# An FFN weight in two float32r parts in place of three bfloat16 parts, its rows widened by ScalarE

### Which function is being tuned?

```python
def ref(x, q_weight, k_weight, v_weight, w_weight, u_weight, styles):   # H = 256, 16 heads of 16
    x = layernorm(x * s1)
    q, k, v = project(x) * demodulation                 # v also times s2
    out = softmax(q @ k.T / 4) @ v
    return (out @ w_weight.T) * w_dc + (v_flat @ u_weight.T) * u_dc

def ffn(x, weight, bias, delta_w, delta_act):
    x_q = mxfp4_pseudo_quant(x, delta_act)              # blocks of 32: scale * (a 4-bit float)
    w_q = mxfp4_pseudo_quant(weight, delta_w)           # the scale of a block is any float32
    return einsum('bsd,od->bso', x_q, w_q) + bias

return x + ffn(ref(x, ...), ...)
```

### What was edited?

The weight is held as two float32r parts (rounded, and the remainder) where it was three bfloat16 parts, so `ffn_rows` issues 8 matmuls in place of 12 for a unit. Both operands then have to be float32r: a new buffer `e_rows` (the memory of `select`, which is done with by then) takes the turned rows, widened by an ACT copy. That copy stands in ACT's program ahead of the exponentials of step g, where g + 3 is the step of the FFN. It waits for the transposing DMA of its unit, and, `e_rows` being a single buffer, for the FFN of the unit before. DVE's split of the weight goes from four operations to two.

```diff
--- before.py
+++ after.py
@@ -155,7 +155,7 @@
         ww_T = sb("ww_T", [P, B, C, H], F32)
         style_sq = ww_T[:].rearrange("p b c o -> p (b c o)").rearrange("p (b h) -> p b h", b=B)
         w_skip = sb("w_skip", [P, B, C, H], F32)
-        ffn_w3 = sb("ffn_w3", [P, 3, C, H], BF16)
+        ffn_w2 = sb("ffn_w2", [P, 2, C, H], F32R)
         styles = sb("styles", [P, B, 2 * H], F32)
         style_cols = sb("style_cols", [P, B, C], F32)
         v_sb = sb("v_sb", [P, PAIRS, KT, P], F32)
@@ -202,6 +202,8 @@
 
 
         E_BUFS = 2
+
+        e_rows = select[:].rearrange("p m a n -> p (m a n)")
         e_val = ffn_tmp[:, 0:2, :]
         e_magic = ffn_tmp[:, 2:4, :]
         e_fp4 = late[:, 0:2 * BANK].rearrange("p (a n) -> p a n", a=2)
@@ -258,6 +260,7 @@
         quant_ready = sem("quant_ready")
         last_quantised = sem("last_quantised")
         turned = [sem(f"turned{i}") for i in range(2)]
+        rows_widened = sem("rows_widened")
         late_cond = sem("late_cond")
         late_turned = sem("late_turned")
         late_copied = sem("late_copied")
@@ -399,7 +402,7 @@
             def turn_rows(u):
                 sp.wait_ge(quant_ready, u + 1)
                 if u >= 2:
-                    sp.wait_ge(spare_full, spare["ffn", u - 2] + 1)
+                    sp.wait_ge(rows_widened, u - 1)
                 sp.dma_start_transpose(e_qT[:, u % 2, :].rearrange("p (a n) -> p a n", n=P), e_q[:, u % 2, :]).then_inc(turned[u % 2], 16)
 
             def store_out(u):
@@ -599,7 +602,15 @@
             for i in range(2):
                 square_styles(1, i)
 
+            def widen_rows(u):
+                act.wait_ge(turned[u % 2], 16 * (u // 2 + 1))
+                if u > 0:
+                    act.wait_ge(spare_full, spare["ffn", u - 1] + 1)
+                nc.scalar.activation(e_rows[:], e_qT[:, u % 2, :], ACT.Copy).then_inc(rows_widened, 1)
+
             for g in range(ALL):
+                if g + 3 in spare_at and spare_at[g + 3][0] == "ffn":
+                    widen_rows(spare_at[g + 3][1])
                 for h in range(2):
                     i = 2 * g + h
                     act.wait_ge(scores_ready, i + 1)
@@ -610,13 +621,12 @@
                     nc.scalar.activation(probs[:, at:at + 2 * BANK], ps[:, bank:bank + 2, :].rearrange("p a n -> p (a n)"),
                                          ACT.Exp, scale=SCALE).then_inc(exp_done, 1)
 
+            for u in LATE_FFN:
+                widen_rows(u)
             for i, u in enumerate(AFTER):
                 act.wait_ge(late_turned, i + 1)
-                if i == 0:
-                    act.wait_ge(spare_full, spare["ffn", 4] + 1)
-                else:
-                    act.wait_ge(late_ffn, 1)
-                nc.scalar.activation(e_qT[:, u % 2, :], ps[:, 4 + i, 0:BANK // 2].bitcast(BF16), ACT.Copy).then_inc(late_copied, 1)
+                act.wait_ge(late_ffn, i + 1)
+                nc.scalar.activation(e_rows[:], ps[:, 4 + i, 0:BANK // 2].bitcast(BF16), ACT.Copy).then_inc(late_copied, 1)
 
 
         @block.vector
@@ -938,11 +948,9 @@
                 elif kind == "skip":
                     nc.vector.tensor_copy(w_skip[:, name[1], :, :], bank.rearrange("p (c o) -> p c o", c=C)).then_inc(spare_free, 1)
                 elif kind == "ffnT":
-                    f = [ffn_w3[:, i, :, :].rearrange("p c o -> p (c o)") for i in range(3)]
-                    step(nc.vector.tensor_copy(f[0], bank))
-                    step(nc.vector.tensor_tensor(t1, bank, f[0], ALU.subtract))
-                    step(nc.vector.tensor_copy(f[1], t1))
-                    nc.vector.tensor_tensor(f[2], t1, f[1], ALU.subtract).then_inc(spare_free, 1)
+                    high, low = (ffn_w2[:, i, :, :].rearrange("p c o -> p (c o)") for i in range(2))
+                    step(nc.vector.tensor_copy(high, bank))
+                    nc.vector.tensor_tensor(low, bank, high.bitcast(F32), ALU.subtract).then_inc(spare_free, 1)
                 elif kind == "cond":
                     quantise(name[1], tile_blocks(bank), spare_free)
                 elif kind == "ffn":
@@ -1093,10 +1101,10 @@
             def ffn_rows(bank, u):
 
                 for t in range(2):
-                    for i in range(3):
+                    for i in range(2):
                         for c in range(C):
-                            ins = nc.tensor.matmul(bank[:, t * H:(t + 1) * H], e_qT[:, u % 2, (t * C + c) * P:(t * C + c + 1) * P],
-                                                   ffn_w3[:, i, c, :], start=(i == 0 and c == 0), stop=(i == 2 and c == C - 1))
+                            ins = nc.tensor.matmul(bank[:, t * H:(t + 1) * H], e_rows[:, (t * C + c) * P:(t * C + c + 1) * P],
+                                                   ffn_w2[:, i, c, :], start=(i == 0 and c == 0), stop=(i == 1 and c == C - 1))
                 return ins
 
             def early_job(name):
@@ -1175,7 +1183,7 @@
                     if name[2] == 0:
                         return
                 elif kind == "ffn":
-                    pe.wait_ge(turned[name[1] % 2], 16 * (name[1] // 2 + 1))
+                    pe.wait_ge(rows_widened, name[1] + 1)
                     ins = ffn_rows(bank, name[1])
                 ins.then_inc(spare_full, 1)
 
@@ -1286,7 +1294,7 @@
                 ins.then_inc(late_cond, 1)
             for u in LATE_FFN:
                 pe.wait_ge(spare_free, len(fills))
-                pe.wait_ge(turned[u % 2], 16 * (u // 2 + 1))
+                pe.wait_ge(rows_widened, u + 1)
                 ffn_rows(ps[:, LATE_BANK[u], :], u).then_inc(late_ffn, 1)
             for i, u in enumerate(AFTER):
                 if i == 0:
```

### What does the profiler show before the change?

The page is one execution under the profiler, slowest core; times in us unless marked ns, Lnnn a source line. Parts: engine busy times, 40 slices in busy tenths (PEclk is TensorE's granted clock), DMA queues, the critical chain, the costliest instruction groups (busy, mean ns, idle before and its releaser), DMA issues.

```text
span 358.8 us, 5521 instructions
## 1 busy us (share of the span) xinstructions
PE 332.7 (93%) x2072; PEld 137.1 (38%) x2072; DVE 199.1 (55%) x501; ACT 261.6 (73%) x308; POOL 24.2 (7%) x35
## 2 busy tenths in 40 slices
PE   6968998999899999999898999999999999999944
PEld 6734533233233233343333333244434333433632
DVE  3944365688856273645824483818280943444593
ACT  6466769777979877888876868869697798868000
POOL 4000000000000000000010020002030200012020
PEclk9978999999999999999999999999999999999985
DMA  7800376001706700570045000450174000001002
GB/s 210 273 3 7 97 179 190 3 0 41 174 23 46 247 5 3 142 212 2 0 106 132 2 15 2 115 121 11 36 185 98 16 32 29 0 16 46 0 0 90
DMA packets 15829, 26.06 MB, mean 73 GB/s; under 512 B 7728, under 2 KB 9648, under 8 KB 15408
## 3 DMA queue, kind: packets, MB, share of 16 engines
q1 hardware_dynamic: 15792, 25.58, 28.0%
HBM read 6.96 MB, written 2.10 MB: 25 GB/s over the span
## 4 chain that ended last, share of the span: by engine, by line
PE 74%; DVE 18%; ACT 3%; issue 2%; DMA 1%; SPq 0%; DVEq 0%; ACTq 0%
PE ps L1266 30%; PE ps L1248 19%; PE ps L1039 8%; PE ps L1085 5%; PE ps L1067 4%; PE ps L1089 4%; DVE pv_scaled L862 4%; PE ps L1098 2%; DVE pv_T L852 2%; ACT probs L610 1%; DMA probs<-in_x_dram 1%; PE ps L1075 1%; DVE bn L657 1%; DVE attn_T L866 1%; DVE small L798 1%
## 5 line engine op out<-in xcount | busy, mean ns | idle before, releaser
L610 ACT ACTIVATE probs<-ps 128x1024 f32<-128x1024 f32 x256 | 239.3, 1045 | 58.4 <-PE ps L1248 56.9
L1266 PE MATMUL ps<-probs,v_cur 128*32 128x512 f32 x1024 | 136.1, 604 | 0.9 <-DVE pv_T L852 0.5
L1248 PE MATMUL ps<-q_stack,k_stack 64*128 64x512 f32 x512 | 94.9, 448 | 1.0 <-ACT q_stack L552 1.0
L1248 PEld LDWEIGHTS ps<-q_stack,k_stack 64*128 64x128 f32 x512 | 39.4, 184 | 108.5 <-ACT probs L610 84.7
L1266 PEld LDWEIGHTS ps<-probs,v_cur 128*32 128x32 f32 x1024 | 20.4, 108 | 49.0 <-issue 39.9
L1039 PE MATMUL ps<-xn_T,wqk_T 128*128 128x512 f32 x64 | 33.8, 660 | 4.6 <-ACT xn_T L536 4.4
L862 DVE TENSOR_TENSOR pv_scaled<-pv_T,pv_inverse 32x256 f32<-32x256 f32 x64 | 31.2, 488 | 1.2
L798 DVE TENSOR_REDUCE small<-ps 128x16 f32<-128x512 f32 x8 | 5.5, 685 | 41.4 <-PE ps L1089 41.4
L852 DVE STREAM_TRANSPOSE pv_T<-ps 128x512 f32<-128x512 f32 x16 | 11.4, 716 | 30.6 <-PE ps L1266 30.6
L905 DVE TENSOR_SCALAR parts<-ps,demod 128x512 fp32r<-128x512 f32 x12 | 8.9, 738 | 26.0 <-PE ps L1039 25.7
L1039 PEld LDWEIGHTS ps<-xn_T,wqk_T 128*128 128x128 f32 x64 | 12.0, 205 | 19.6 <-issue 19.0
(11 more groups left out here) (124 smaller groups left out, 228.9 us busy)
## 6 DMA issues: line engine op xcount, KB each, us to landing
q_stack<-parts SPq DMA_DIRECT2D x56, 128.0 KB, 2.6
k_stack<-parts SPq DMA_DIRECT2D x56, 128.0 KB, 3.0
x_res<-in_x_dram SPq DMA_DIRECT2D x3, 1024.0 KB, 4.9
out_dram<-late SPq DMA_DIRECT2D x8, 256.0 KB, 2.5
probs<-in_x_dram SPq DMA_DIRECT2D x2, 256.0 KB, 4.4
probs<-in_x_dram SPq DMA_DIRECT2D x1, 512.0 KB, 6.3
k_stack<-parts SPq DMA_DIRECT2D x8, 64.0 KB, 2.1
q_stack<-parts SPq DMA_DIRECT2D x8, 64.0 KB, 2.1
```

The lines of the kernel that those rows point to most:

```text
L610: nc.scalar.activation(probs[:, at:at + 2 * BANK], ps[:, bank:bank + 2, :].rearrange("p a n -> p (a n)"), ACT.Exp, scale=SCALE).then_inc(e ...
L1248: ins = nc.tensor.matmul(ps[:, 2 * (i % S_BUFS) + tile, :], k_stack[rows, a, h, kt * P:(kt + 1) * P], q_stack[rows, a, h, qh * BANK:(qh + ...
L1266: ins = nc.tensor.matmul(ps[j * HEAD_W:(j + 1) * HEAD_W, PV_BANK, :], v_cur[:, a, kt, j, :], probs[:, at:at + BANK], start=(kt == 0), stop ...
```

### How long did it take before?

| what | value |
|---|---|
| time, median of 3 (lowest to highest) | 360.23 us (359.74 to 361.51) |
| the profiled execution's own time; its span | 360.66 us; 358.8 us |
| mean granted clock of TensorE | 0.973 |
| PE busy | 332.7 us, 93% |
| ACT busy | 261.6 us, 73% |
| DVE busy | 199.1 us, 55% |
| POOL busy | 24.2 us, 7% |
| the chain that ended last: PE, DVE, ACT | 74%, 18%, 3% |
| one step without a side job, PE, start to start | 1.66 us |
| last exponential ends | 332.7 us |
| end of the step loop to the end of the span | 333.8 to 358.8 us |

### What did the forecast say?

PE was taken as the limit of the step loop, ACT close behind. 360.2 - 1.1 (weight split) + 0.5 (unit 2) + 3.8 (unit 3) + 3.0 (unit 4) = 366.4 us, range 363.0 to 370.5 us.

### Did it help?

Change in run time: +3.8%.

| | before | after |
|---|---|---|
| time, median | 360.47 us (5 runs) | 374.31 us (5 runs, 373.45 to 374.89) |
| ratio, 95% interval | | 1.0385 (1.0353 to 1.0417) |
| span of the profiled execution | 358.8 us | 371.7 us |
| mean granted clock | 0.973 | 0.966 |

The change costs 13.8 us; 366.4 us was forecast. The kernel is slower, as forecast, by more than twice the amount. The profiled execution is the fastest of the five, so the traces differ by less, 12.9 us.

What follows compares the result with a forecast made beforehand.

Steps and rivals of the forecast that it cites:

- this mechanism: In the step loop, ACT waits in order for the transposing DMA; a late exponential stops PE within about a step.
- Units 3 and 4, the stall itself: Widening ahead of steps 106 and 119: ACT arrives at 283.2 and 312.0 us, rows at 287.6 and 318.2 us.
- Catching up after unit 4: After the unit 4 copy, 18 exponentials take 16.9 us from 318.8 us, ending at 335.7 us: 3.0 us more.
- The clock: In the stalls of the step loop, PE's clock might fall, making the time more than 366.4 us; no size given.
- Units 0 and 1 have their rows in time: At the widening copies of units 0 and 1, the rows are there in time; no loss counted.
- At unit 2, priced at 0.5 us: At the widening copy of unit 2, the rows just miss ACT, costing 0.5 us.
- The split of the weight: DVE's shorter split gives back about 1.1 of the 1.6 us for which PE waited on it.
- the matmuls: In a unit's FFN, eight float32r weight loads alone take 1.47 us against 1.48 us for twelve bfloat16 matmuls: no gain.

### Why was the prediction right in kind and less than half in size?

**The main cause.** ScalarE executes in order, and the change put a wait for a transposing DMA ahead of its exponentials. The change took the kernel from 360.5 to 374.3 us. In the changed kernel ACT stood idle for 17.2 us in four such waits; TensorE, with only three chunk buffers of scores, stood idle behind it and then ran part of the way at the low clock. With the copies moved to the FFN's own step the kernel took 358.1 us; with the copies left in place, but reading a constant so that there was no DMA to wait for, 357.8 us; and the kernel before, with nothing added but the copies and their waits, took 373.9 us against 374.3 us for the whole change. The prediction named this mechanism and its place, and it had its price too low. The Trainium skill (PSUM — Partial Sum Buffer, "Engine vs sequencer instructions") says that ScalarE's queue is strictly first in, first out; the timelines agree: in unit 4 ACT was idle from 318.3 to 324.4 us, and the exponentials behind the copy started at 325.0 us.

**Units 3 and 4, the stall itself: right.** It was forecast that ACT would reach the copy of unit 3 about 4 us and that of unit 4 about 6 us before the rows. The idle times were 4.33 and 6.11 us. With the copy, the next exponential started 4.9 and 6.7 us after ACT was ready (5.0 and 6.8 us were forecast). Up to the first matmuls after the wait PE lost 3.9 us at unit 3 and 5.0 us at unit 4.

**Catching up after unit 4: wrong.** The step that failed was to let ACT run its 18 remaining exponentials back to back, 16.9 us, so that its idle gaps would take back 3.8 of 6.8 us and only 3.0 us would be left at the end of the loop. 7.7 us were lost at this unit and 0.3 us came back. The kernel before shows why. These gaps of ACT were waits for PE, and PE had no time to spare (ACT's rows of the kernel before, then its window of 300 to 332.7 us: length, busy time and count of PE, PEld, DVE, ACT and POOL, then the granted clock, DMA share, GB/s):

```profile
315.39 5.61 ACT L610 ACTIVATE probs<-ps 128x1024 f32<-128x1024 f32 x6 [1.47 <-PE ps L1248]
322.29 3.77 ACT L610 ACTIVATE probs<-ps 128x1024 f32<-128x1024 f32 x4 [1.29 <-PE ps L1248]
327.06 5.61 ACT L610 ACTIVATE probs<-ps 128x1024 f32<-128x1024 f32 x6 [1.00 <-PE ps L1248]
```

```profile
300.00:332.70 32.70, 32.42 (x216) 12.98 (x208) 14.38 (x33) 25.81 (x28) 4.65 (x4) 1.00 0.07 17
```

PE was busy for 32.42 of 32.70 us. What it loses in a stall there it can't make up, and ACT, behind the stall, waits for it again: four idle gaps, 4.3 us together. In the changed kernel with filler matmuls in the stall of unit 4, which kept the clock up, 1.9 us of such gaps remained and 5.1 us were lost at this unit, still 2 us more than forecast.

**The clock: named, but not in the sum.** The prediction had one sentence, "if PE's clock falls in the stalls, it is more", and no price. The mean granted clock was 0.72 behind the wait of unit 3 and 0.58 behind that of unit 4, with stretches at the lower of its two levels. The two steps behind each wait took 1.55 and 2.7 us more than the same steps of the kernel before, at full clock. With the stall of unit 4 filled, the clock stayed at 1.00 and 2.6 us came back; the stall of unit 3 was not filled, so its 1.55 us are read from the trace alone. That is about 4 us of the missing time.

**"Units 0 and 1 have their rows in time": wrong for unit 1.** This was not worked out from the rows. GpSimd had ended the rows at 245.7 us, but SyncE issued the turn of unit 1 only at 248.7 us, after the store of unit 0; ACT was ready for it at 249.9 us and the rows came at 252.8 us, 4.1 us after the issue, not 2.5 us. It cost 1.3 us. In the kernel before with the copies and their waits alone, where the rows took 2.5 us, ACT waited 0.97 us and PE lost nothing. At unit 2, priced at 0.5 us, 2.1 us were lost: the turn stood in SyncE's queue until 4.6 us after the rows were ready, they came 3.2 us after the issue, and the copy comes on top. This could be read from the kernel before, where ACT was free at 270.8 us and SyncE issued this turn at 270.7 us.

**The gains: one right, one missed.** The split of the weight gave 1.2 us (1.1 us forecast): TensorE's wait for it fell from 1.62 to 0.43 us. For the matmuls no gain was counted, because eight weight loads of 184 ns come to 1.47 us. The loads took 189 ns each, but overlapped; of these rows the first is of the kernel before, the second of the changed kernel:

```profile
292.89 1.48 PE L1098 MATMUL ps<-ffn_w,late 128*128 128x256 bf16 x12
...
284.51 1.21 PE L1106 MATMUL ps<-ffn_w,select 128*128 128x256 f32 x8
```

Eight matmuls took 1.21 us of PE where twelve took 1.48 us, 0.27 us less in an FFN step, and 0.7 us less at the low clock behind the loop. In the first two of the five FFN steps this went on a wait for DVE two steps later.

**The sum.** Forecast +6.2 us. Unit 1 adds 1.3, unit 2 1.6, unit 3 1.6 (nearly all of it the clock) and unit 4 4.7 us (2.0 for the catching up, 2.7 for the clock); the FFN's matmuls take off 1.0 us in the loop and 0.7 us behind it, the split 0.1 us, and 0.6 us of start-up, where nothing was changed, are chance. That gives 6.2 + 9.2 - 2.4 = 13.0 us, where the profiled executions differ by 12.9 us.

### What carries over to other kernels?

A wait for a DMA belongs on an engine at the last place in its program that still serves the consumer. "Three steps ahead" looked safe for the consumer, but this engine already ran about two steps ahead of it, and every item behind the wait pays for it. Compare when the engine arrives with when the data lands, for each unit, and look at what stands ahead of the transfer in its own queue. Count a stall of TensorE with what follows it, the steps at the low clock and the feeding engine's own load, and let a backlog shrink only by idle time of the engine that is the limit: here that was 0.3 us in 32.7 us. Here the same change with the copies later turned 3.9% slower into 0.5% faster.

### What did the runs show of the hardware that was not expected?

- The low clock after a stall lasted differently for the same idle time: after 4.45 us of idle PE two weighted sums took 1.93 us each in the changed kernel (mean clock 0.58 over 326 to 334 us), but only one in the kernel with the waits alone (0.79).
- Eight float32r matmuls of 128 x 256 with a weight load ahead of each took 1.21 us at full clock; one takes about 0.28 us by its row, so they start (1.21 - 0.28) / 7 = 133 ns apart, closer than the 189 ns that each load lasts in its row. Here the length of a load in the profile was not the spacing of loads.
- The transposing DMA of 256 rows took about 2.5 us to land in most cases and 3.2 us at unit 2 of the changed kernel. At unit 1 it took 4.1 us, where its issue on SyncE's queue also took 2.51 us in place of 1.25 us. The DMA view of the changed kernel from 248.2 to 253 us has one transfer more than that of the kernel before at this place:

```profile
q8 instruction: 1, 0.02, 2.0%
late<-late SPq DMA_TRANSPOSE x1, 4.1
```

A transfer of instructions fell beside the turn of unit 1 in all four kernels with the float32r weight, and there the turn took 4.1 to 4.5 us; it did not in the two with the bfloat16 weight, and there it took 2.5 us. That the one delays the other is not shown: no run moved it.
